# Masked adjacency layer: three buffers for the negatives, summed behind their own chunk

## What was changed

`neg` has three buffers in place of two, and GpSimd's wait follows it. TensorE sums the negatives of chunk c right behind the blocks of chunk c. The last chunk of each group is still checked on ScalarE.

```diff
+    NEGS = 3
...
-        neg = sb("neg", [P, 2, 2, GW], BF16)
+        neg = sb("neg", [P, NEGS, 2, GW], BF16)
...
-                if n >= 2:
-                    pool.wait_ge(neg_used, n - 1)
-                nc.gpsimd.tensor_scalar(neg[:, n % 2, 0:nb, 0:w], a_ring[:, q % SLOTS, 0:nb, 0:w], 0.0, -BIG,
+                if n >= NEGS:
+                    pool.wait_ge(neg_used, n - NEGS + 1)
+                nc.gpsimd.tensor_scalar(neg[:, n % NEGS, 0:nb, 0:w], a_ring[:, q % SLOTS, 0:nb, 0:w], 0.0, -BIG,
...
-                        mm = nc.tensor.matmul(ps[:, 0, SIGN_COL:SIGN_COL + 1], neg[:, n % 2, s, k * P:(k + 1) * P],
+                        mm = nc.tensor.matmul(ps[:, 0, SIGN_COL:SIGN_COL + 1], neg[:, n % NEGS, s, k * P:(k + 1) * P],
...
-                    if c > 0 and not sign_on_act(g, c - 1):
-                        sum_negatives(g, c - 1)
+                    if not sign_on_act(g, c):
+                        sum_negatives(g, c)
```

## The program it belongs to

```python
h = jnp.maximum(_layernorm(x, axis=-1), 0.0)
adj = A * (y @ y.T)
row_l1 = jnp.maximum(jnp.sum(jnp.abs(adj), axis=1, keepdims=True), EPS)
support = (adj / row_l1) @ h
out = x + (1.0 - AL) * support + AL * h0
```

## The kernel as it stood

| | before |
|---|---|
| time, median of 3 | 291.27 us (289.29 to 291.39) |
| profiled execution, its own time | 292.26 us |
| its span | 290.4 us |
| TensorE matmul busy | 244.6 us (84%) |
| VectorE busy | 257.4 us (89%) |
| ScalarE busy | 206.8 us (71%) |
| GpSimd busy | 206.6 us (71%) |
| GpSimd waiting for TensorE's sums of negatives | 58.7 us, 39 times |
| one chunk's sum of negatives in the chain of waits (30 matmuls) | 0.73 us |
| moved by DMA | 109.30 MB, mean 376 GB/s |

### Its profile

One profiled execution on the slowest core, in us unless ns is written; L12 is line 12 of the kernel. 1 busy time (PEld: TensorE's weight loads), 2 busy tenths in 40 slices (PEclk: granted clock), 3 DMA queues, 4 the chain that ended last, 5 costly groups with the idle time before them and its releaser, 6 DMA issues.

```text
span 290.4 us, 10372 instructions
## 1 busy us (share of the span) xinstructions
PE 244.6 (84%) x4736; PEld 234.9 (81%) x4736; DVE 257.4 (89%) x248; ACT 206.8 (71%) x185; POOL 206.6 (71%) x99
## 2 busy tenths in 40 slices
PE   2407978699999999799993999989897989999980
PEld 0007978699999999789993999989796989999980
DVE  0999999999999999999984999989897999999913
ACT  3586889999586588876664686767699636878830
POOL 7039578858899999945889299976745267676730
PEclk9999989599999999979998699999998999999995
DMA  7999999999999999999999999999989899999402
GB/s 202 423 402 409 417 418 416 422 374 329 421 419 415 417 420 418 415 420 417 419 421 421 416 419 419 417 418 418 414 326 366 282 392 419 413 409 408 193 2 91
DMA packets 18060, 109.30 MB, mean 376 GB/s; under 512 B 1392, under 2 KB 1472, under 8 KB 18000
## 3 DMA queue, kind: packets, MB, share of 16 engines
q1 hardware_dynamic: 17216, 105.90, 90.5%
q10 hardware_dynamic: 752, 2.66, 2.3%
q0 software_dynamic: 48, 0.08, 0.1%
HBM read 105.89 MB, written 2.62 MB: 374 GB/s over the span
## 4 chain that ended last, share of the span: by engine, by line
PE 35%; DVE 28%; DMA 19%; POOL 9%; issue 8%; SPq 0%; DVEq 0%; POOLq 0%
DMA a_ring<-adj_t 17%; DVE m_ring L530 16%; PE ps L393 14%; PE ps L395 13%; POOL neg L271 6%; PE ps L415 6%; DVE out_sb L556 3%; DVE stats L491 3%; POOL x_sb L258 2%; DMA x_sb<-x 2%; DVE out_sb L478 1%; POOL h_full L256 1%; DVE ps L515 1%; PE ps L405 1%; DVE rem_m L522 1%
## 5 line engine op out<-in xcount | busy, mean ns | idle before, releaser
L530 DVE SCALAR_TENSOR_TENSOR m_ring<-ps,label_col,a_ring 128x1920 bf16<-128x1920 uint8 (+1 forms) x117 | 221.1, 1946 | 12.8 <-DMA a_ring<-adj_t 11.0
L393 PE MATMUL ps<-h_sb,m_ring 128*128 128x129 f16 x1560 | 199.3, 225 | 30.4 <-DVE m_ring L530 12.9
L337 ACT ACTIVATE junk<-a_ring 128x3840 uint8<-128x3840 uint16 (+3 forms) x60 | 174.5, 2908 | 61.4 <-DMA a_ring<-adj_t 56.6
L271 POOL TENSOR_SCALAR neg<-a_ring 128x3840 bf16<-128x3840 f32 (+1 forms) x57 | 168.6, 2966 | 58.7 <-PE ps L415 58.7
L395 PE MATMUL ps<-h_sb,m_ring 128*128 128x128 f16 x1560 | 199.2, 227 | 0.0
L393 PEld LDWEIGHTS ps<-h_sb,m_ring 128*128 128x128 bf16 x1560 | 156.6, 101 | 35.1 <-issue 20.4
L395 PEld LDWEIGHTS ps<-h_sb,m_ring 128*128 128x128 bf16 x1560 | 155.3, 100 | 1.3 <-issue 1.1
L415 PE MATMUL ps<-h_sb,neg 128*128 128x1 f16 x1520 | 46.4, 163 | 0.6 <-issue 0.4
L415 PEld LDWEIGHTS ps<-h_sb,neg 128*128 128x128 bf16 x1520 | 44.2, 96 | 0.9 <-issue 0.8
L321 ACT ACTIVATE h_full<-x_sb,shift,rstd 128x128 f32<-128x128 f32 x40 | 15.8, 479 | 3.3 <-issue 2.1
L248 POOL CAST h_sb<-h_full 128x1280 f16<-128x1280 f32 x4 | 5.0, 1260 | 13.1 <-ACT h_full L321 13.1
(11 more groups left out here) (57 smaller groups left out, 49.5 us busy)
## 6 DMA issues: line engine op xcount, KB each, us to landing
a_ring<-adj_t SPq DMA_DIRECT2D x38, 1920.0 KB, 15.3
a_ring<-adj_t SPq DMA_DIRECT2D x19, 1160.0 KB, 8.4
x_sb<-x SPq DMA_DIRECT2D x4, 640.0 KB, 16.2
h_full<-h ACTq DMA_DIRECT2D x4, 640.0 KB, 9.1
a_ring<-adj_t SPq DMA_DIRECT2D x2, 960.0 KB, 13.3
result<-out_sb SPq DMA_DIRECT2D x2, 960.0 KB, 14.9
result<-out_sb SPq DMA_DIRECT2D x1, 640.0 KB, 3.3
a_ring<-adj_t SPq DMA_DIRECT2D x1, 580.0 KB, 6.2
```

Of the source, the lines that this page charges most:

```text
L271: nc.gpsimd.tensor_scalar(neg[:, n % 2, 0:nb, 0:w], a_ring[:, q % SLOTS, 0:nb, 0:w], 0.0, -BIG, ALU.min, ALU.max).then_inc(neg_made, 1)
L337: nc.scalar.activation(junk[k % 2][:, 0:nb * w].rearrange("p (b i) -> p b i", i=w), a_u16[:, q % SLOTS, 0:nb, 0:2 * w:2], ACT.Copy, accum_ ...
L393: nc.tensor.matmul(acc(k, 0, W1), m, h_sb[:, b, 0:W1], start=(b == 0 and k % PER_BANK == 0), stop=False, skip_group_check=True)
L530: nc.vector.scalar_tensor_tensor(m_ring[:, at % MR, 0:WIDTH[g]], label_row[g], label_col[:, b:b + 1], a_ring[:, q % SLOTS, b % 2, 0:WIDTH[ ...
```

## Forecast, written ahead of the run

From 60 to 210 us the adjacency stream was taken to bind, in the third group TensorE. Gains of 1.5 + 0.7 + 0.5 = 2.7 us of 291.3 gave 288.5 us, range 285 to 291.7 us.

## Timing with the edit

The edit cost 1.1% of the run time.

The changed kernel takes 293.86 us (median of 7 runs, 292.48 to 294.68). The kernel before, run again beside it, takes 290.64 us (7 runs, 289.29 to 291.39). The ratio is 1.0113, with a 95% interval of 1.0081 to 1.0146: slower by about 1.1%, where 288.5 us was forecast, with a range of 285 to 291.7 us. They leave out the few runs that were over 1.5% above the fastest of their kernel.

What follows compares the result with a forecast made beforehand.

Steps and rivals of the forecast that it cites:

- GpSimd's 58.7 us of waiting: GpSimd's waits for TensorE's sums in the kernel before; most was called slack whose removal returns nothing.
- The hole in the stream: Adjacency stream at 60 to 80 us, 369 GB/s against about 418, 2.3 us lost; to shrink by about 1.5 us.
- The sum moved out of the second group's end: TensorE's deferred sum at the second group's end, 0.73 us in the chain of waits, now falls before TensorE's idle time.
- 0.5 us at the start of the third group: Third group, TensorE 97% busy: its first sum moves into idle time at the group's start, gaining about 0.5 us.
- The way to the other side: TensorE waits in order for late negatives, 1 us in each of four chunks, then slower clock: 294 us; held unlikely.

## Review

### Why the prediction was wrong

The main cause of the loss is that GpSimd, no longer waiting for TensorE, ran four clamps without a pause from 23.26 to 36.70 us, and two small operations of VectorE with two SBUF inputs stood still until a clamp ended: 3.29 and 3.34 us in place of 0.19 and 0.22. The changed kernel takes 293.86 us (1.0113 of before). With GpSimd made to wait for those operations, and everything else as changed, it takes 290.05 us (0.9992). The kernel before with one extra clamp put into GpSimd's pause takes 295.10 us (1.0145).

How 6.2 us of standstill became a loss can be followed in the profiled executions, whose spans are 2.5 us apart. VectorE starts the third chunk's mask 6.2 us late and the seventh's 4.7 us late (62.60 against 57.89); 1.5 us came back because three later operations that a clamp had held in the kernel before were held for less (0.19 against 1.02 us, 3.56 against 3.96, 2.29 against 2.55). The seventh chunk's slot is reloaded at 66.95 us in place of 63.72, only 3.2 us late, as before it was GpSimd that held it. The stream, at 347 GB/s from 50 to 80 us where it had 387, loses 2.9 us more (40 x 30 / 418). The eighteenth chunk of the second group then starts at 207.39 us, not 204.88: 2.5 us. The second group closes 1.8 us late (222.15 against 220.36), as its end got 0.7 us shorter. The third group takes 0.7 us longer (62.70 against 61.99), which makes 2.5 again; that last 0.7 us is less than the third group varies between executions, and TensorE's granted clock was 0.93 there from 226 to 240 us, so partly at the lower of 1.2 and 2.4 GHz, where it was 1.00 before; so it is not put down to the standstill.

- **The step that failed: removing GpSimd's waits for TensorE was priced at nothing on the cost side ("Most of GpSimd's 58.7 us of waiting is slack and returns nothing").** The prediction asked what these waits cost and not what other engines did in them. In the first one (30.0 to 33.38 us) VectorE found the variances of the layer norm's second stage. With the wait gone that work stood still for 6.2 us, and the transfer lost at 50 to 80 us grew by 2.9 us where it was to shrink by 1.5. The trace before held the sign: an operation of 30 columns took 1.09 or 1.02 us beside a clamp and 0.19 us in the pauses. The Trainium skill, on its page "SBUF — State Buffer", section "Who interferes with whom", states that a VectorE instruction with two SBUF inputs contends with a GpSimd instruction that reads SBUF, and that the shared pair of ports is an exclusive lock for which the order of issue decides who blocks. By that rule each such operation ends with the clamp that it met, and the traces agree (3.29 and 3.34 us, ending within 0.1 us of the clamps' ends).
- **The hole in the stream was to shrink by 1.5 us, as GpSimd's late clamp would no longer hold the reload of the seventh chunk's slot.** The first half held: with the changed kernel and GpSimd held back only beside those operations, that reload moved from 63.72 to 60.85 us. Of these 2.9 us, 1.5 come from VectorE and not GpSimd being last, as forecast, and 1.4 from VectorE itself starting the chunk sooner (56.49 against 57.89 us). The stretch from 50 to 80 us rose from 387 to 403 GB/s, which is 1.1 us of transfer. But in the profiled executions the second group's chunks start only 0.4 us sooner at the eighth (156.40 against 156.80), 1.0 at the seventeenth (198.30 against 199.34) and 0.4 again at the eighteenth (204.50 against 204.88), and the time is 0.9992 of before. Where the rest went is not settled. In the changed kernel as it stands VectorE sets the reload, as forecast, only later.
- **The sum moved out of the second group's end was to give 0.7 us.** In that stretch this is what happened. From the start of the eighteenth chunk's mask to the closed sums TensorE needs 15.48 us before (220.36 - 204.88), 15.48 with three buffers and the old order, and 15.48 in the kernel before with a fill in GpSimd's pause; it needs 14.76 with the change and 14.75 with the new order and two buffers. In the changed kernel with GpSimd held it was 15.95 us: there VectorE waited 1.85 us for that chunk from the stream, and TensorE's granted clock was 0.74 from 206 to 210 us and 0.83 from 210 to 214, so partly at the lower of 1.2 and 2.4 GHz, where before it was 1.00; so that execution does not show the gain. No kernel's time shows it either: the new order alone took 1.0027 of before.
- **0.5 us at the start of the third group was not seen.** From the second group's closed sums to the third's it took 61.99 us before, 62.70 with the change, and 60.37 to 61.67 in the six profiled executions of the other kernels, with either order. The term is smaller than that spread. Nor does the row of the kernel before that it was read from single TensorE out: from 250 to 260 us VectorE is busy for 9.71 of 10 us, beside TensorE's 9.74, and the stream runs at 414 GB/s.
- **The way to the other side was named with nearly the right time, 294 us, and the wrong mechanism.** That the number came so near was luck. TensorE was to wait in order for negatives that came too late. It waits for them 1.1 us in all, twice, and the kernel with the same order and GpSimd held loses nothing.

Of the two parts of the change, either removes GpSimd's first pause, but in the traced executions the loss comes only with a second stop. With three buffers and the old order the kernel took 294.02 us; an execution of 291.48 us had one operation stopped, one of 293.80 us two. With the new order and two buffers it took 290.69 us, and its profiled execution had one stop. One stop puts the reload at 63.8 us, where GpSimd had put it before, so it costs nothing; two put it at 67. What decides, as far as these traces go, is the sum that GpSimd's fourth clamp waits for. With one part alone TensorE begins that sum near 33 us (33.09 in the execution of 291.48 us, 32.20 in that of 293.80, 33.01 with the new order), so that its 0.9 us end close to the end of the third clamp, and there may be a gap of 0.8 us in which the small operations pass, or none. With both parts it waits for a sum that began at 28.41 us, so there is no gap, and all seven runs of the changed kernel lie at 292.48 us or above.

### What to carry to other kernels

Before a wait is taken away from GpSimd, look in the trace at what VectorE does during that wait: small operations with two SBUF inputs that pass in a pause can each be held for a whole GpSimd instruction once the pause is gone. Such a stop shows as busy time of VectorE, not as waiting, so compare equal operations: one that lasts 0.19 us here and 1 or 3 us there, and ends with a GpSimd instruction, was standing still. Where other work waits for that short chain, let GpSimd wait for it too, as two added waits did here; they brought the changed kernel back to 0.9992 of before (0.9958 to 1.0027), and not below it.

### What the runs showed of the hardware

- The stop depends on what GpSimd's instruction does. A clamp that reads SBUF stopped tensor_tensor and scalar_tensor_tensor with two SBUF inputs for up to 3.3 us; a fill of 3.31 us that reads nothing left three of them at 0.19 to 0.21 us. The Trainium skill, on its page "SBUF — State Buffer", section "Who interferes with whom", says that such a VectorE instruction does not contend with a GpSimd instruction that only writes, and the three agree. A fourth such operation took 2.36 us; it stood behind the stopped one of the next point.
- The fill did stop a float32 tensor_scalar with one SBUF input, for 2.45 us in place of 0.18, and a clamp stopped the same one for 3.25. The same section of the Trainium skill says that `tensor_scalar` can enter modes that take the shared pair of ports, where its operands allow it; no run here shows in which mode it ran.
- VectorE's masks, with one tensor input in PSUM and one in SBUF, ran beside GpSimd's work at their usual length: in the changed kernel 29 of them from 62.60 us on took 61.70 us (2.13 each) with GpSimd busy 39.7 of the 40 us from 60 to 100, and two of them at 37.37 us took 4.34 (2.17 each) with GpSimd idle.
- It goes both ways: in the changed kernel two clamps from 50.98 us on, beside VectorE's one-hot check of 3.56 us, took 7.31 us in place of 6.74. In the kernel before with a clamp or a fill added, GpSimd's subtraction started just behind that check; it took 3.10 and 3.11 us in place of 2.54, and the check 0.82.
- Less than a microsecond in when a clamp starts decides between one stop and two. With three buffers and the old order the small operations passed in a gap of 0.78 us between two clamps in one execution and met the next clamp in another, 291.48 against 293.80 us.
